# A conditioned transformer layer in fp32: the opening part reordered, staging and score banks doubled there, FFN conditioning placed in the attention of batch 0

### What is the reference?

```python
xn = modulate(layernorm(x), cond @ wt_attn + bt_attn)     # x*(1+scale)+shift
q, k, v = xn @ wq + bq, xn @ wk + bk, xn @ wv + bv
out = softmax(q @ k.T / sqrt(32)) @ v                     # by head
x = x + out @ wo + bo
xn = modulate(layernorm(x), cond @ wt_ffn + bt_ffn)
x = x + gelu(xn @ w1 + b1) @ w2 + b2
```

### Which lines change?

- Loads: the FFN conditioning weights leave the opening; their halves are loaded at slot 61 of pass -1 and slot 5 of pass 0. The biases `bo` and `b2` come as one row each and are spread over the partitions by TensorE. The other weights are issued without the wait for the second conditioning result, all but `wo`, which waits for the first.
- First splits: the low parts of the first K and Q pieces are made by VectorE, the rest by GpSimd. In the opening TensorE turns the first two blocks of x between the halves of the conditioning.
- Head group 1 of batch 0 has a staging tile of its own; its K and Q are evacuated at slots 47 and 48 instead of 54 and 55, and V at slots 49 to 52.
- The first four heads' score pairs alternate between `st_pair` and `s_pair`.
- The FFN conditioning is made in pass 0, in bank `TR`, at slots 3 to 7 and 11 to 15. The warm-up has 20 matmuls instead of 15.

```diff
-              [at(f"wt_raw_ffn{h}", [P, KD, D], xnT_place + h * 4 * TILE) for h in range(2)]]
+              [at(f"wt_raw_ffn{h}", [P, KD, D], xnT_place + (1 - h) * 4 * TILE) for h in range(2)]]
+    staging_second = at("staging_second", [P, 4, T], xnT_place + 4 * TILE)
+    xt_second = at("xt_second", [P, T], stack_place)
...
-        W_PIECES = [("k", 0), ("q", 0), ("v", 0), ("k", 1), ("q", 1), ("v", 1), ("o", 0), ("o", 1)]
-        W_SPLIT_AT = {36: ("v", 0), 41: ("k", 1), 45: ("q", 1), 47: ("v", 1), 48: ("o", 0), 49: ("o", 1)}
+        W_PIECES = [("k", 0), ("q", 0), ("v", 0), ("k", 1), ("v", 1), ("q", 1), ("o", 0), ("o", 1)]
+        W_FIRST = 2
+        W_SPLIT_AT = {36: ("v", 0), 41: ("k", 1), 45: ("v", 1), 49: ("q", 1), 51: ("o", 0), 54: ("o", 1)}
...
-        FIRST = {("v", 0): [44, 44, 45, 45], ("k", 1): [46] * SUB, ("q", 1): [47] * SUB, ("v", 1): [56, 57, 59, 61]}
+        FIRST = {("v", 0): [44, 44, 45, 45], ("k", 1): [46] * SUB, ("q", 1): [47] * SUB, ("v", 1): [49, 50, 51, 52]}
...
-                return 54 + (kind == "q")
+                return 47 + (kind == "q")
...
-                         56: [(1, 4)], 60: [(1, 5)], 61: [(1, 6)], 62: [(1, 7)]},
+                         52: [(1, 4)], 56: [(1, 5)], 60: [(1, 6)], 62: [(1, 7)]},
...
-        CONDITION_AT = {slot: (1 - i // KD, i % KD) for i, slot in enumerate((49, 51, 52, 54, 55, 57, 58, 60))}
-        T_COPY_AT, T_TURN_AT, MODULATION_AT = {55: 1, 61: 0}, {62: 1, 63: 0}, 63
-        T_BANKS = [[ps[4], ps[5]], [ps[0], ps[1]]]
+        WT_LOAD_AT = {(-1, 61): 1, (0, 5): 0}
+        CONDITION_AT = {3: (1, [0, 1]), 4: (1, [2, 3]), 11: (0, [0, 1]), 12: (0, [2, 3])}
+        T_COPY_AT, T_TURN_AT, MODULATION_AT = {5: 1, 13: 0}, {6: 1, 14: 0}, {7: "scale", 15: "shift"}
+        T_BANKS = [[ps[4], ps[5]], [TR, TR]]
...
+        def staging_for(bb, g):
+            return staging_second if (bb, g) == (0, 1) else staging
+        def s_banks(bb, pair):
+            first = bb == 0 and pair < SUB * HG // 2
+            return (ST, st_pair) if first and pair % 2 == 0 else (S, s_pair)
...
+                            if (b, tau) == (0, 0):
+                                pe.wait_ge(max_done, SUB * HG // 2 - 1)
...
-                            wait(pe, max_done, 32 * (b + rel) + (SUB * h + s) // 2)
+                            pair = (SUB * h + s) // 2
+                            wait(pe, max_done, 32 * (b + rel) + pair - (b == -1))
...
+                                if b == 0 and when == 9:
+                                    pe.wait_ge(mod_step, 5)
+                                if b == 0 and when == 17:
+                                    pe.wait_ge(mod_done, 2)
...
-                        if b == -1 and tau in CONDITION_AT:
-                            h, k = CONDITION_AT[tau]
-                            condition(1, h, k)
+                        if b == 0 and tau in CONDITION_AT:
+                            h, ks = CONDITION_AT[tau]
+                            if ks[0] == 0:
+                                pe.wait_ge(neg_copied, 3 - h)
+                            for k in ks:
+                                condition(1, h, k)
...
+                for i in range(2):
+                    pe.wait_ge(bias_landed[i], DMA)
+                    pe.matmul(ps[2 + i][:], ones_row[0:1, :], bias_rows[0:1, i, :], start=True, stop=True).then_inc(bias_spread, 1)
...
+                for i, bias_b in enumerate((bo_b, b2_b)):
+                    act.wait_ge(bias_spread, i + 1)
+                    act.activation(bias_b[:], ps[2 + i][:], ACT.Copy).then_inc(bias_copied, 1)
...
+                def split_first_weight(n, count):
+                    hi, lo, words = w_piece(n, 0)
+                    dve.wait_ge(w_hi_done, count)
+                    dve.tensor_tensor(r(lo), words, hi, ALU.subtract).then_inc(w_lo_first, 1)
...
-                modulation(0)
+                modulation(0, "scale")
+                split_first_weight("k", 1)
+                modulation(0, "shift")
                 for f in range(KD):
                     dve.wait_ge(xt_copied, f + 1)
-                    split_turned(xn_hi, xn_lo, lnT[0], 0, f, (xt, recip_b)[f % 2])
+                    split_turned(xn_hi, xn_lo, lnT[0], 0, f, (xt, xt_second)[f % 2])
+                split_first_weight("q", 2)
...
-                for n, h in (("k", 0), ("q", 0), ("k", 1), ("q", 1)):
-                    sp.dma_start(w_raw[n][:, h], W_IN[n][h]).then_inc(w_landed[n, h], DMA)
-                sp.wait_ge(t_ready, 2)
...
-                sp.dma_start(bo_b[:], bo.rearrange("(a d) -> a d", a=1).partition_broadcast(P)).then_inc(bias_landed, DMA)
-                sp.dma_start(b2_b[:], b2.rearrange("(a d) -> a d", a=1).partition_broadcast(P)).then_inc(bias_landed, DMA)
-                load_condition(1, wt_ffn)
+                for n, h in W_PIECES:
+                    if n == "o" and h == 0:
+                        sp.wait_ge(t_ready, 1)
+                    load_weight(n, h)
```

More of the change, by code:

```diff
@@ L106, in conditioned_layer @@
     staging = sb("staging", [P, 4, T])
+    ones_row = sb("ones_row", [1, P])
     bo_b = sb("bo_b", [P, D])
@@ L131, in conditioned_layer @@
     rows = at("rows", [P, 2, T], u_place)
+    bias_rows = at("bias_rows", [1, 2, D], u_place)
     ROW = 96
@@ L137, in conditioned_layer @@
     wt_raw = [[at(f"wt_raw_attn{h}", [P, KD, D], p_place + h * 4 * TILE) for h in range(2)],
-              [at(f"wt_raw_ffn{h}", [P, KD, D], xnT_place + h * 4 * TILE) for h in range(2)]]
+              [at(f"wt_raw_ffn{h}", [P, KD, D], xnT_place + (1 - h) * 4 * TILE) for h in range(2)]]
     w_raw = {"k": at("w_raw_k", [P, 2, KD, HALF], pf_place), "q": at("w_raw_q", [P, 2, KD, HALF], halves_place),
-             "v": at("w_raw_v", [P, 2, KD, HALF], p_place), "o": at("w_raw_o", [P, 2, KD, HALF], p_place + 4 * TILE)}
-    recip_b = sb("recip_b", [P, T])
-    t_rows = [[at(f"t_rows_attn{h}", [NB, D], attnT_place + h * TILE) for h in range(2)], [xt, recip_b]]
+             "v": at("w_raw_v", [P, 2, KD, HALF], xnT_place), "o": at("w_raw_o", [P, 2, KD, HALF], p_place + 4 * TILE)}
+    t_rows = [[at(f"t_rows_attn{h}", [NB, D], attnT_place + h * TILE) for h in range(2)], [xt, xt]]
+    staging_second = at("staging_second", [P, 4, T], xnT_place + 4 * TILE)
     sums = sb("sums", [HG * 16, T // 16])
@@ L167, in conditioned_layer @@
         ACC, HB, TB = ps[0:4], ps[4:6], ps[6:8]
-        vec_landed, cond_landed, bias_landed = sem("vec_landed"), sem("cond_landed"), sem("bias_landed")
+        vec_landed, cond_landed, bias_landed = sem("vec_landed"), sem("cond_landed"), [sem(f"bias_landed{i}") for i in range(2)]
+        row_ones_done, bias_spread, bias_copied = sem("row_ones_done"), sem("bias_spread"), sem("bias_copied")
         wt_landed = [[[sem(f"wt_landed{i}_{h}_{k}") for k in range(0, KD, 2)] for h in range(2)] for i in range(2)]
@@ L176, in conditioned_layer @@
         mod_step, mod_done = sem("mod_step"), sem("mod_done")
-        w_hi_done, w_lo_done = sem("w_hi_done"), sem("w_lo_done")
+        w_hi_done, w_lo_first, w_lo_done = sem("w_hi_done"), sem("w_lo_first"), sem("w_lo_done")
         x_landed, stats_done, mv_done = sem("x_landed"), sem("stats_done"), sem("mv_done")
@@ L265, in conditioned_layer @@
                         26: [(0, 12)], 27: [(0, 13)], 29: [(0, 14)], 32: [(0, 15)]}}
-        WARM_UP = 15
+        WARM_UP = 20
         STEPS = NB * KF
@@ L285, in conditioned_layer @@
         DONE_STEP = {KF + 1: 0, STEPS: 1}
-        CONDITION_AT = {slot: (1 - i // KD, i % KD) for i, slot in enumerate((49, 51, 52, 54, 55, 57, 58, 60))}
-        T_COPY_AT, T_TURN_AT, MODULATION_AT = {55: 1, 61: 0}, {62: 1, 63: 0}, 63
-        T_BANKS = [[ps[4], ps[5]], [ps[0], ps[1]]]
-        MOD_BANK = [[ps[7][:, 0:KD * NB], ps[6][:, 0:KD * NB]], [ps[7][:, h * KD * NB:(h + 1) * KD * NB] for h in range(2)]]
+        WT_LOAD_AT = {(-1, 61): 1, (0, 5): 0}
+        CONDITION_AT = {3: (1, [0, 1]), 4: (1, [2, 3]), 11: (0, [0, 1]), 12: (0, [2, 3])}
+        T_COPY_AT, T_TURN_AT, MODULATION_AT = {5: 1, 13: 0}, {6: 1, 14: 0}, {7: "scale", 15: "shift"}
+        T_BANKS = [[ps[4], ps[5]], [TR, TR]]
+        MOD_BANK = [[ps[7][:, 0:KD * NB], ps[6][:, 0:KD * NB]], [TR[:, 0:KD * NB]] * 2]
         POOL_KT = [(3,), (1, 3)]
@@ L366, in lagging, with weights_split @@
             return (0 if u >= 0 else -1), (u % 64) // SUB, u % SUB
-        def weights_split(pe, n, h):
-            wait(pe, w_lo_done, W_PIECES.index((n, h)) + 1)
+        def weights_split(eng, n, h):
+            i = W_PIECES.index((n, h))
+            if i < W_FIRST:
+                eng.wait_ge(w_lo_first, i + 1)
+            else:
+                eng.wait_ge(w_lo_done, i + 1 - W_FIRST)
         def fw_split(eng, j):
@@ L472, in attend @@
                         if n == 0:
-                            wait(pe, mod_done, 2)
+                            wait(pe, mod_done, 1)
                         if kt == 0:
@@ L532, in one_pass @@
                             for e in range(2):
```

(113 more changed lines are left out.)

### What did one profiled run look like?

The page is one execution under the profiler, slowest core; times in us unless marked ns, Lnnn a source line. Parts: engine busy times, 40 slices in busy tenths (PEclk is TensorE's granted clock), DMA queues, the critical chain, the costliest instruction groups (busy, mean ns, idle before and its releaser), DMA issues.

```text
span 480.2 us, 7449 instructions; the slowest of 8 cores (473.2 to 480.2 us)
## 1 busy us (share of the span) xinstructions
PE 438.1 (91%) x1926; PEld 321.7 (67%) x1926; DVE 311.4 (65%) x408; ACT 248.7 (52%) x328; POOL 147.0 (31%) x129
## 2 busy tenths in 40 slices
PE   4877699999899999899987868999998999999997
PEld 4156156777577767577654536788886888888885
DVE  2251368898898889778889985745439665433433
ACT  0354038789887878577777935531213543333310
POOL 5249002363232328335365632140076000000000
PEclk9889799999999999899998979999999999999999
DMA  6769163254316172612513131461211345333102
GB/s 179 261 198 282 46 132 95 52 121 92 89 26 144 38 183 70 140 27 58 114 24 111 33 90 34 167 197 67 87 45 46 119 143 175 93 110 106 44 1 87
DMA packets 28535, 49.54 MB, mean 103 GB/s; under 512 B 6608, under 2 KB 6736, under 8 KB 28496
## 3 DMA queue, kind: packets, MB, share of 16 engines
q1 hardware_dynamic: 28496, 49.08, 36.8%
HBM read 29.92 MB, written 2.10 MB: 67 GB/s over the span
## 4 chain that ended last, share of the span: by engine, by line
PE 76%; DVE 8%; issue 6%; ACT 5%; DMA 4%; SPq 1%; ACTq 0%; DVEq 0%
PE ps L500 17%; PE st_pair L604 9%; PE s_pair L604 9%; PE ps L444 8%; PE s_pair L533 6%; PE ps L482 5%; PE st_pair L522 5%; PE ps L484 5%; PE ps L396 4%; PE ps L454 4%; DMA stack<-staging 2%; DMA wt_raw_attn<-wt_attn 2%; PE ps L418 2%; ACT p_full L736 2%; DVE p_lo L870 1%
## 5 line engine op out<-in xcount | busy, mean ns | idle before, releaser
L1063 POOL TENSOR_TENSOR p_lo<-p_full,p_hi 128x512 fp32r<-128x512 f32 x48 | 65.6, 1367 | 136.6 <-ACT p_hi L739 136.2
L905 DVE TENSOR_REDUCE neg_max<-s_pair 128x2 f32<-128x1024 f32 x64 | 78.2, 1222 | 38.4 <-PE s_pair L533 38.4
L736 ACT ACTIVATE p_full<-st_pair 128x1024 f32<-128x1024 f32 x64 | 65.5, 1023 | 29.4 <-PE st_pair L522 18.9
L739 ACT ACTIVATE p_hi<-p_full 128x1024 fp32r<-128x1024 f32 x64 | 67.8, 1060 | 13.5 <-PE ps L484 4.2
L870 DVE TENSOR_TENSOR p_lo<-p_full,p_hi 128x1024 fp32r<-128x1024 f32 (+1 forms) x64 | 68.8, 1074 | 1.7 <-ACT p_hi L739 1.7
L482 PE MATMUL ps<-p_hi,v_op 128*65 128x512 f32 x120 | 48.3, 403 | 9.9 <-ACT u_sb L691 6.0
L997 DVE CAST p_hi<-p_full 128x512 fp32r<-128x512 f32 x32 | 15.4, 482 | 64.6 <-PE s_pair L604 60.4
L781 ACT ACTIVATE p_full<-ps,vec 128x512 f32<-128x512 f32 x32 | 21.9, 684 | 62.4 <-PE ps L500 62.4
L661 ACT ACTIVATE w_ring<-raw 128x512 fp32r<-128x512 f32 x58 | 35.6, 626 | 33.6 <-PE s_pair L604 25.6
L500 PE MATMUL ps<-xnT,w_ring 128*128 128x512 f32 x192 | 49.1, 402 | 1.6 <-ACT p_full L781 1.3
L604 PE MATMUL st_pair<-w_ring,p_hi 128*128 128x512 f32 x192 | 48.8, 390 | 1.1 <-DVE p_hi L999 1.1
(11 more groups left out here) (138 smaller groups left out, 587.9 us busy)
## 6 DMA issues: line engine op xcount, KB each, us to landing
raw<-w SPq DMA_DIRECT2D x64, 256.0 KB, 2.7
stack<-staging SPq DMA_DIRECT2D x96, 128.0 KB, 2.4
halves<-u_sb SPq DMA_DIRECT2D x56, 64.0 KB, 2.0
wt_raw_attn<-wt_attn SPq DMA_DIRECT2D x4, 512.0 KB, 10.5
wt_raw_ffn<-wt_ffn SPq DMA_DIRECT2D x4, 512.0 KB, 17.2
xz<-x_part SPq DMA_DIRECT2D x2, 1024.0 KB, 6.1
xz<-x_part SPq DMA_DIRECT2D x2, 512.0 KB, 6.5
w_raw_k<-wk SPq DMA_DIRECT2D x2, 512.0 KB, 15.0
```

What stands on the lines that cost most here:

```text
L736: act.activation(p_full[:, pair, :], st_pair[:], ACT.Exp, scale=SCALE).then_inc(full_done, 1)
L739: act.activation(r(p_hi[:, pair, :]), p_full[:, pair, :], ACT.Copy).then_inc(exp_done, 1)
L905: dve.tensor_reduce(neg_max[:, h // 2 % 2, h % 2, s:s + 2], s_pair[:], AX.X, ALU.max, negate=True).then_inc(max_done, 1)
L1063: pool.tensor_tensor(r(p_lo[:, kt, :]), p_full[:, kt, :], p_hi[:, kt, :], ALU.subtract).then_inc(split_pool, 1)
```

### What were the times without the change?

| | us |
|---|---|
| time, median of 3 runs | 485.25 (483.82 to 485.91) |
| profiled execution, its own time | 481.73 |
| its span (slowest core, 7) | 480.2 |
| TensorE matmuls busy | 438.1 (91%) |
| VectorE busy | 311.4 (65%) |
| ScalarE busy | 248.7 (52%) |
| GpSimd busy | 147.0 (31%) |

### Did it help?

Run time went down by 1.4%.

The changed kernel takes 476.3 us (median of 4 runs, 475.44 to 477.14) beside 484.53 us for the kernel before on the same chips: ratio 0.9856, 95% interval 0.9829 to 0.9882, that is 7.0 us less, and 8.2 us less by the medians. The profiled execution took 475.44 us, its span 473.9 us on core 5.

The account below looks back on a forecast made before the run. The prediction took the opening to be bound by chains, not by TensorE. Its terms, 5.7 + 3.5 + 6.8 - 5.5 = 10.5 us off 485.25, gave about 475 us, 8 in 10 between 471 and 479.5.

Parts of the forecast that it names:

- drop the wait for the first stack copies whole, 5.7 us: Before the first scores: 5.73 us of idle TensorE behind 2 MB of FFN weights and two broadcast biases goes, saving 5.7 us.
- 3.5 us from the shorter chain upstream: Opening ahead of the stack copies: table load off the chain, first weight splits on VectorE and reordered conditioning save 3.5 us.
- with two bank pairs the score stretch (first scores to first transposed ones) takes 12.5 us instead of 19.3: First to first transposed scores: runs at VectorE's pace, maxima 9.8 us plus about 2.7 us of evacuations, saving 6.8 us.
- a pair of conditioning matmuls costs 0.95 us, so eight cost 3.8: FFN conditioning moved into attention: eight matmuls cost 3.8 us, with transposes and bank waits 5.5 us given back.
- the shared turning bank's handovers cost 15 us: Conditioning in attention: six handovers of some 2.5 us each beside 3.8 us of matmuls, ending at 488 us; little weight, slower 0.03.

### Why was the prediction right, and where its terms were off?

The prediction was 475 us, 471 to 479.5; 476.3 us was measured. The main cause, shown by undoing parts: the kernel is faster because its opening reaches the first transposed scores 15 us earlier on average (18 us on the slowest core). Three parts of the change are each needed for most or all of the net gain: 2 MB of FFN weights out of the way of the first copies into the stack, a second pair of score banks, and a second staging tile. From the first exponential to the ninth it gives back 9.2 us, mainly because the FFN conditioning moved from a place where leaving it out gained nothing into one that TensorE fills.

- Step "drop the wait for the first stack copies whole, 5.7 us": right. The wait was 5.73 us on the profiled core and 4.9 us on average, and it is gone. With the old load order put back, 2 MB included, it returned (4.3 to 7.6 us) and the kernel took 486.46 us against 484.3 before any change; with that order but without the 2 MB it took 476.07 us. The prediction named two causes, the 2 MB and the broadcast biases; without the first, the second cost nothing.
- Step "3.5 us from the shorter chain upstream": over-sized. The named causes are seen (the table load lies at 10.4 us, off the chain; the slow cast is gone), but the first K matmul is only 2.0 us earlier on average and 2.7 on the slowest core, and no run undid these parts one by one. A part of that is the granted clock of the first conditioning, which the prediction did not ask for. Cores that had 1.00 from 10 to 15 us start the first K matmul at 25.3 us on average before and 24.0 after, the others at 27.2 and 25.5; so at a like clock the gain is 1.4 to 1.7 us, and the rest comes from five cores instead of three at full clock. In the kernel after, the chain of waits passes through these conditioning matmuls on six of eight cores. Here it is on core 1, at 1.00, and then on core 4, at 0.74 (start, duration, what):

```profile
11.68 3.59 PE ps L435 x8
```

```profile
11.29 5.29 PE ps L435 x8
```

  On core 5 the chain starts with the K weights instead; from there it reaches pass 0, where the moved conditioning (L435) lies on it:

```profile
6.43 12.91 DMA w_raw_k<-wk
...
57.48 1.81 PE ps L435 x4
...
62.03 1.81 PE ps L435 x4
```

- Step "with two bank pairs the score stretch (first scores to first transposed ones) takes 12.5 us instead of 19.3": right in kind, 10.9 us measured on average, so 8.3 us saved where 6.8 were forecast; part of the evacuations counted into it was done before the first scores. With one bank pair alone put back the stretch took 17.75 us and the kernel 484.26 us, no gain at all.
- Step "a pair of conditioning matmuls costs 0.95 us, so eight cost 3.8": wrong, and the term that was mis-sized. "x2" in a row counts records, and one fp32 matmul of this form leaves two; the row of 0.95 us was one matmul. The tile's rows of the kernel after show 16 records for the eight matmuls of the loop, and the weight loads stand 0.43 us apart:

```profile
L435 PE MATMUL ps<-wt_raw_ffn,condT x16: 591/592/592, 57.4 to 79.7; 128*2 128x512 f32 x16
```

```profile
57.41 1.88 PE L435 MATMUL ps<-wt_raw_ffn,condT 128*2 128x512 f32 x4
...
57.84 0.08 PEld L435 LDWEIGHTS ps<-wt_raw_ffn,condT 128*2 128x2 f32 x1 [0.34 <-issue]
58.27 0.09 PEld L435 LDWEIGHTS ps<-wt_raw_ffn,condT 128*2 128x2 f32 x1 [0.34 <-issue]
```

  (Columns of the first: duration in ns, least, median and most; first and last start.) Two matmuls take 1.88 us, so eight take 7.5 us, and 9.2 us were given back where 5.5 were forecast. With six of the eight left out, the stretch from the first exponential to the ninth took 28.6 us instead of 33.3, and the kernel 471.23 us.
- The Trainium skill, page "FP8 and Floating Point Precision", section "TensorE Precision Notes", says that true fp32 takes four passes through the array, and the Trainium skill, page "TensorE: Matmul & The Clock Gate", section "Wait — 56ns, not 53.3ns?", gives 215.7 ns for 512 columns at the full clock; an estimate by the two is 0.86 us a matmul. The trace agrees: two records 0.43 us apart.
- Rival "the shared turning bank's handovers cost 15 us": fell. From the first exponential to the ninth TensorE was idle for 0.5 us on average after the change and 1.4 us before, so all the handovers together cost at most those 0.5 us in waits. Its busy time grew by 10.1 us there: 7.5 are the matmuls and 0.8 the two turns (0.40 and 0.41 us).
- Overlooked by the prediction: the granted clock where the conditioning now stands. In the first 3.2 us after the first exponential it was 0.50 to 0.60 on all eight cores, and 1.00 on all eight before; ahead of it, on core 5, TensorE had waited for the maxima at a granted 0.62 from 47.3 us on. At half the clock for some 3 us, an estimate is 1.5 us, about what is left of the 10.1. No run separates it.
- The sum came out near the measured gain (10.5 us forecast, 8.2 measured by the medians) partly by luck, because errors of opposite sign offset: 9.0 us (first scores on the slowest core, 50.5 to 41.5; 6.9 on average) and 8.3 us (stretch) less 9.2 us make 8.1 us, where 9.2 + 6.8 - 5.5 = 10.5 was forecast.
- Not foreseen: the second staging tile, to which the prediction gave no term, is worth most of the gain too. With one tile again the kernel took 482.55 us, partly because the FFN weights then reached pass 0 late.
- With the six conditioning matmuls left out of the kernel before, its time did not move (ratio 1.0004, 0.9965 to 1.0044): without them TensorE waited for the maxima, at a lower granted clock. The move had a price because it took them out of a place that had room; whether the parts of the opening could keep their gain with the conditioning left there was not tried.

### What carries over to other kernels?

Price work that moves by the engine that limits its new place, from records of one instruction, not from a row's "x" count; of the same eight matmuls, six could be left out between waits without any gain, and in a full stretch the eight cost 7.5 us. When parts of a change each remove one wait of the same stretch, undoing any of them can return the whole net gain, so their worths do not add up to it. Keep bulk loads out of the way of small copies on the critical path: here the copies were issued at 34 us either way, and the first scores waited for them only where 2 MB had been issued some 10 us ahead. Look at the granted clock at the start of a stretch too, since it can fall in the waits ahead of it.

### What was not expected of the hardware?

- Leaving six conditioning matmuls out of the kernel before, from a stretch full of waits, did not shorten it (20.3 us on average against 19.2): the granted clock there was 0.65 on one core, instead of 0.90 on another in the kernel before. With TensorE waiting for the maxima, as in the second half of the score stretch with the single bank pair put back, the granted clock was 0.50 and a pair of score matmuls took 1.19 us; it takes 0.62 in pass 0 at 1.00.
- The granted clock of the opening differs between cores of one execution: from 10 to 15 us, where the first conditioning runs, three of eight cores had 1.00 in the kernel before and five in the kernel after; the others had 0.50 to 0.79. On the core that the page before shows TensorE had idled 4.50 us ahead of it and was granted 0.50. At 1.00 the first eight records took 3.59 us on one core of the kernel after, at 0.74 they took 5.29 on another. The change also makes the warm-up longer (20 matmuls instead of 15); whether that raised the number of cores at full clock was not tried.
